# Accumulating scatters in place of gather, add and scatter in a second mixture of experts

**Profile.** One profiled execution on the slowest core, in us unless ns is written; L12 is line 12 of the kernel. 1 busy time (PEld: TensorE's weight loads), 2 busy tenths in 40 slices (PEclk: granted clock), 3 DMA queues, 4 the chain that ended last, 5 costly groups with the idle time before them and its releaser, 6 DMA issues. The chain is left out here.

```text
span 2318.6 us, 35173 instructions
## 1 busy us (share of the span) xinstructions
PE 1997.0 (86%) x10969; PEld 1591.8 (69%) x10970; DVE 1055.3 (46%) x2262; ACT 648.1 (28%) x1204; POOL 638.4 (28%) x767
## 2 busy tenths in 40 slices
PE   6514299985999999999959999999999999389997
PEld 4302188864888888888738878777777787267776
DVE  5528622215777777777535323323222232333333
ACT  1204333334444444444334121211211112011111
POOL 0673211112333333333210010101001010256665
PEclk9757599997999999999979999999999999689999
DMA  5465577753222222222143202303021125667675
GB/s 204 93 203 201 181 241 247 246 169 131 77 88 84 85 85 82 81 81 82 42 132 123 91 34 76 110 1 110 14 96 64 47 109 182 227 191 208 182 205 158
DMA packets 168911, 293.49 MB, mean 127 GB/s; under 512 B 26065, under 2 KB 71314, under 8 KB 167852
## 3 DMA queue, kind: packets, MB, share of 16 engines
q1 hardware_dynamic: 131252, 191.38, 25.9%
q0 software_dynamic: 37568, 100.90, 13.4%
HBM read 165.27 MB, written 138.49 MB: 131 GB/s over the span
## 5 line engine op out<-in xcount | busy, mean ns | idle before, releaser
L796 PE MATMUL ff_ps_g<-ff_hh,arena 128*128 128x512 f32 x1056 | 270.2, 405 | 17.3 <-DMA ff_hh<-h2T 11.6
L796 PE MATMUL ff_acc<-arena,ff_aT 128*128 128x512 f32 x1056 | 260.9, 396 | 0.0
L796 PE MATMUL ff_ps_u<-ff_hh,arena 128*128 128x512 f32 x1056 | 260.3, 395 | 0.0
L1918 DVE TENSOR_TENSOR ff_act<-ff_ps_u,ff_sg 128x512 f32<-128x512 f32 x88 | 60.9, 692 | 419.2 <-PE ff_ps_u L796 350.2
L796 PEld LDWEIGHTS ff_ps_g<-ff_hh,arena 128*128 128x128 f32 x1056 | 197.8, 191 | 66.0 <-issue 21.4
L796 PEld LDWEIGHTS ff_acc<-arena,ff_aT 128*128 128x128 f32 x1056 | 198.5, 188 | 48.2
L796 PEld LDWEIGHTS ff_ps_u<-ff_hh,arena 128*128 128x128 f32 x1056 | 197.9, 187 | 48.5
L796 PE MATMUL e_ps_y<-M,e_xT 128*128 x864 | 217.6, 401 | 1.6 <-issue 0.6
L1693 POOL DMA_INDIRECT slots<-ff_bt,ff_sent x64 | 62.1, 970 | 537.3 <-DVE ff_sent L1907 499.7
L796 PEld LDWEIGHTS e_ps_y<-M,e_xT 128*128 128x128 f32 x864 | 158.9, 189 | 34.4 <-issue 3.2
L796 PE MATMUL ff_acc<-arena,ff_hh 128*128 x624 | 159.3, 404 | 7.4 <-issue 5.3
(11 more groups left out here) (358 smaller groups left out, 3317.4 us busy)
## 6 DMA issues: line engine op xcount, KB each, us to landing
ff_hh<-slots SPq DMA_DIRECT2D x78, 257.0 KB, 3.3
e_xt<-dispatched SPq DMA_DIRECT2D x72, 256.0 KB, 2.7
routed<-e_yt SPq DMA_DIRECT2D x72, 256.0 KB, 2.1
m_store<-M POOLq DMA_DIRECT2D x64, 256.0 KB, 2.8
h2T<-at_h2T SPq DMA_DIRECT2D x32, 512.0 KB, 3.5
ff_hh<-h2T SPq DMA_DIRECT2D x8, 2048.0 KB, 10.2
arena<-m_store SPq DMA_DIRECT2D x8, 2048.0 KB, 8.1
table<-sp_zero SPq DMA_DIRECT2D x4, 2048.0 KB, 18.7
```

The source lines that it names most:

```text
L796: m = pe.matmul(out, lhs[a], rhs[b], start=first and n == 0, stop=last and n == 2)
L1918: dve.tensor_tensor(act_f[:], ps_u[:], sg[:], ALU.mult).then_inc(act_s, 1)
```

**Old kernel.**

- median of 3 runs: 2322.69 us (2322.49 to 2324.3)
- profiled execution, its own time: 2320.28 us
- its span in the trace: 2318.6 us
- TensorE, busy share: 86%
- VectorE: 46%
- ScalarE: 28%
- GpSimd: 28%
- mean DMA rate: 127 GB/s

**Task.**

```python
def _L0_ffn_ref(x, gate_w, W, atoms, expert_atom_weights, importance, mask_idx):
    xt = x.reshape(-1, H)
    logits = jnp.clip(xt @ gate_w.T, -50.0, 50.0)
    top_w, top_idx = jax.lax.top_k(logits, TOP_K)           # TOP_K = 2
    rw = jax.nn.softmax(top_w, axis=-1)
    ...                                                      # W plus each expert's sparse delta
    return out.reshape(B, S, H)

x = x + 0.5 * _L0_ffn_ref(_layernorm(x), ...)
x = x + _L0_attn_ref(_layernorm(x), ...)                     # attention, then a gated feed-forward
x = x + 0.5 * _L0_ffn_ref(_layernorm(x), ...)                # "second experts": the change is here
```

**Change tried.** The adds to `out` are done by the scatter itself, as an indirect DMA with an add; the gather is gone, and VectorE only scales. The copy of the token numbers goes from GpSimd to VectorE, three blocks ahead. At the turn to the second choices only the scatter waits for the earlier ones. The 16 paddings are issued by SyncE and ScalarE, eight each; the rows of the first choices are all scattered ahead of those of the second, and the first load waits for the first choices' rows and paddings alone, and no more for the experts' matrices. In the last span's routing the four turned tiles go to PSUM banks of their own, so that TensorE turns them one after another.

```diff
+        def pad(eng, k, part):
+            for ke in range(k * E + part, (k + 1) * E, 2):
+                row = eng.snap(eng.value_load(pad_i[0:1, ke:ke + 1], min_val=0, max_val=(2 * E - 1) * REGION + TOK))
+                eng.dma_start(slots[bass.ds(row, P), :], slots[SPARE:SPARE + P, :]).then_inc(pads[k], 16)
...
             @block.sync
-                sp.wait_ge(placed, NSP + 1)
+                sp.wait_ge(pad_rows, 1)
                 sp.wait_ge(spare_s, 16)
-                for ke in range(2 * E):
-                    row = sp.snap(sp.value_load(pad_i[0:1, ke:ke + 1], min_val=0, max_val=(2 * E - 1) * REGION + TOK))
-                    sp.dma_start(slots[bass.ds(row, P), :], slots[SPARE:SPARE + P, :]).then_inc(pads, 16)
+                for k in range(2):
+                    pad(sp, k, 0)
                 sp.wait_ge(gone[0], NSP // 2 * 2 * TS * 16)
                 sp.wait_ge(gone[1], (NSP // 2 - 1) * 2 * TS * 16)
-                sp.wait_ge(gone_last, 2 * TS * 16)
-                sp.wait_ge(pads, 32 * E)
                 sp.wait_ge(tab_s, 2)
-                sp.wait_ge(m_in, 16 * E)
+                sp.wait_ge(gone_last[0], TS * 16)
+                sp.wait_ge(pads[0], 16 * E)
                 def load(n, r, q, k):
...
+                    if isinstance(n, int) and n == HALF:
+                        sp.wait_ge(gone_last[1], TS * 16)
+                        sp.wait_ge(pads[1], 16 * E)
                     wait(sp, sent_out[r], q * 16)
...
             @block.gpsimd
-                    for t in range(TS):
-                        for k in range(2):
+                    for k in range(2):
+                        for t in range(TS):
                             pool.indirect_dma_start(slots, ...)
...
-                def gather(n, r, q, k):
...
+                def step(n, r, q, k):
+                    if isinstance(n, int) and n == HALF:
+                        for c in range(RING):
+                            pool.wait_ge(sent_out[c], 16 * ((HALF - 1 - c) // RING + 1))
                     pool.wait_ge(idx_in, n + 1)
-                    pool.sem_inc(ordered, 1)
-                    pool.indirect_dma_start(cur[r], None, out, bass.IndirectOffsetOnAxis(ap=idx[r][:], axis=0),
-                                            bounds_check=TOK - 1, oob_is_err=False).then_inc(cur_in[r], 16)
-
-                def scatter(n, r, q, k):
                     pool.wait_ge(summed, n + 1)
                     pool.sem_inc(ordered, 1)
-                    pool.indirect_dma_start(out, bass.IndirectOffsetOnAxis(ap=idx[r][:], axis=0), cur[r], None,
+                    pool.indirect_dma_start(out, bass.IndirectOffsetOnAxis(ap=idx[r][:], axis=0), cur[r], None, compute_op=ALU.add,
                                             bounds_check=TOK - 1, oob_is_err=False).then_inc(sent_out[r], 16)
...
             @block.scalar
+                act.wait_ge(pad_rows, 1)
+                act.wait_ge(spare_s, 16)
+                for k in range(2):
+                    pad(act, k, 1)
                 act.wait_ge(up_s, NSP * NF)
...
             @block.vector
+                def take_index(n, r, q):
+                    dve.wait_ge(xt_in[r], q * 16 + 16)
+                    wait(dve, sent_out[r], q * 16)
+                    dve.sem_inc(ordered, 1)
+                    dve.tensor_copy(idx[r][:], xt[r][:, D + 1:D + 2].bitcast(I32)).then_inc(idx_in, 1)
+
                 def add(n, r, q, k):
+                    m = n + AHEAD
+                    if not isinstance(n, int) or m < 2 * HALF:
+                        take_index(m, (r + AHEAD) % RING, q + (r + AHEAD) // RING)
                     m = n + 1
                     if not isinstance(n, int) or m < 2 * HALF:
                         take_x_low(m, (r + 1) % RING)
                     dve.wait_ge(y_made, n + 1)
-                    dve.wait_ge(cur_in[r], q * 16 + 16)
                     gate = xt[r][:, D + 2:D + 3] if k == 0 else xt[r][:, 0:1]
-                    dve.scalar_tensor_tensor(out=cur[r], in0=ps_y[r], scalar=gate.bitcast(F32), in1=cur[r],
-                                             op0=ALU.mult, op1=ALU.add).then_inc(summed, 1)
+                    dve.tensor_scalar(cur[r], ps_y[r], gate.bitcast(F32), None, ALU.mult).then_inc(summed, 1)
+                for n in range(AHEAD):
+                    take_index(n, n, 0)
...
             @block.tensor
                 def turn(s, u, t):
+                    final = isinstance(s, int) and s == NSP
...
-                for f in range(3, 10):
-                    route(NSP, 1, f)
+                for t in range(TS):
+                    turn(NSP, 1, t)
+                multiply(NSP, 0)
+                multiply(NSP, 1)
+                turn_back(NSP, 0)
+                turn_back(NSP, 1)
+                count(NSP)
```

More of the change, by code:

```diff
@@ L1490, in feed_forward @@
     RING = 6
-    LEAD = 2
+    AHEAD = 3
     assert 2 * HALF % RING == 0 and HALF % RING == RING // 2
@@ L1551, in feed_forward @@
         idx = [sb(f"idx{r}", [P, 1], I32) for r in range(RING)]
+        last_T = [t[:].rearrange("p (kc n) -> p kc n", kc=KC) for t in acc]
         ps_X = [t[:].rearrange("p (kc n) -> p kc n", kc=KC) for t in (ps_g, ps_u)]
@@ L1559, in feed_forward @@
             sem(n) for n in ("turned", "copied", "multiplied", "taken", "scored", "clipped", "chose", "counted", "placed", "vec"))
-        pads, end, far_s, m_in, spare_s, gone_last, blank, labels, tab_s = (
-            sem(n) for n in ("pads", "end", "far", "m_in", "spare", "gone_last", "blank", "labels", "tab"))
+        end, far_s, m_in, spare_s, blank, tab_s, pad_rows = (
+            sem(n) for n in ("end", "far", "m_in", "spare", "blank", "tab", "pad_rows"))
+        gone_last = [sem(f"gone_last{k}") for k in range(2)]
+        pads = [sem(f"pads{k}") for k in range(2)]
         xt_in = [sem(f"xt_in{r}") for r in range(RING)]
-        cur_in = [sem(f"cur_in{r}") for r in range(RING)]
         sent_out = [sem(f"sent_out{r}") for r in range(RING)]
@@ L1689, in _ @@
                     pool.wait_ge(placed, r + 1)
-                    src, signal = (bt[u], gone[u]) if r < NSP - 1 else (bt[0], gone_last)
-                    for t in range(TS):
-                        for k in range(2):
+                    src = bt[u] if r < NSP - 1 else bt[0]
+                    for k in range(2):
+                        for t in range(TS):
                             pool.indirect_dma_start(slots, bass.IndirectOffsetOnAxis(ap=sent[u][:, k, t:t + 1], axis=0),
-                                                    src[:, t, 1 - k:1 - k + ROW], None).then_inc(signal, 16)
+                                                    src[:, t, 1 - k:1 - k + ROW], None).then_inc(gone[u] if r < NSP - 1 else gone_last[k], 16)
@@ L1695, in _ @@
                 pool.wait_ge(x_out[0], 16 * NSP // 2)
                 pool.wait_ge(x_out[1], 16 * NSP // 2)
-                pool.wait_ge(tab_s, 2)
-                def gather(n, r, q, k):
-                    pool.wait_ge(xt_in[r], q * 16 + 16)
-                    wait(pool, sent_out[r], q * 16)
-                    pool.sem_inc(ordered, 1)
-                    pool.tensor_copy(idx[r][:], xt[r][:, D + 1:D + 2].bitcast(I32)).then_inc(idx_in, 1)
+                def step(n, r, q, k):
+                    if isinstance(n, int) and n == HALF:
+                        for c in range(RING):
+                            pool.wait_ge(sent_out[c], 16 * ((HALF - 1 - c) // RING + 1))
@@ L1713, in scatter @@
                                             bounds_check=TOK - 1, oob_is_err=False).then_inc(sent_out[r], 16)
[L1715 to L1726, removed]
@@ L1727, in _ @@
-                for n in range(LEAD):
-                    gather(n, n, 0, 0)
                 blocks_of(pool, step)
@@ L1751, in take_turned @@
                     wait(act, multiplied, n // 2)
-                    act.copy(xT[:, :, n % 2 * P:(n % 2 + 1) * P], ps_T[:]).then_inc(copied, 1)
+                    bank = ps_T[:] if n < NT - TS else last_T[n % TS]
+                    act.copy(xT[:, :, n % 2 * P:(n % 2 + 1) * P], bank).then_inc(copied, 1)
                 def take_logits(q):
@@ L1940, in _ @@
                 last = counts[:, :, 0]
-                dve.tensor_copy(pad_i[:], last).then_inc(placed, 1)
+                dve.tensor_copy(pad_i[:], last).then_inc(pad_rows, 1)
                 st.chain(dve.tensor_tensor(blocks[:], last, region[:], ALU.subtract))
@@ L1996, in turn @@
                 def turn(s, u, t):
+                    final = isinstance(s, int) and s == NSP
                     wait(pe, normed, s * TS + t - (TS - 1))
-                    wait(pe, copied, s * TS + t - TS)
+                    if final:
+                        pe.wait_ge(added, NSP)
+                    else:
+                        wait(pe, copied, s * TS + t - TS)
                     for kc in range(KC):
-                        op = pe.transpose(ps_T[:, kc, :], rows[1 - u][:, t, kc * P:(kc + 1) * P], cst["ident"][:])
```

(1 more changed line is left out.)

**Effect.** Run time went up by 0.94%.

The changed kernel takes 2344.66 us (median of 4 runs, 2341.46 to 2345.64), the old one beside it 2322.59 us: a ratio of 1.0094, 95% interval 1.008 to 1.0107. It is slower by 22 us, where 2291 us was forecast.

The account below looks back on a forecast made before the run. The prediction took the ring of scatter and load landings as the blocks' next limit after GpSimd, at 3.25 us each. Savings of 16 + 4 + 11 + 1, less 0.6 for the last scatter, made 31 us: 2291 us, range 2280 to 2314.

Parts of the forecast that it names:

- GpSimd's relief: In the 78 blocks, GpSimd, pacing at 3.46 us each, keeps one accumulating scatter of 1.56 us, well below TensorE's 3.17 us.
- The accumulate's landing: In the blocks' ring, the accumulating scatter lands after 4.5 to 5 us, against 3.7 for a plain one.
- The load, put at 3.2: In the blocks' ring, a load lands after 3.2 us, against 3.4 us in the old trace.
- the count of blocks: In the ring, four blocks cover scatter landing, load landing and 5.2 us of other work: (4.6 + 3.2 + 5.2) / 4 = 3.25 us.
- The 16 us that the blocks were to gain: In the second experts' 78 blocks, each block saves 0.21 us, 16 us in all.
- the 4 us forecast at the turn between the choices: At the turn between choices, no more waiting for a first gather saves about 4 us.
- The way to the slower side that the prediction named: In the blocks, a 2 KB-row accumulate landing after 7.5 us makes them 4.0 us, kernel about 2350 us; slower 0.12.
- The handover: From feed-forward stage to second experts: about 11 us saved by the paddings and 1 us by the routing order.
- the paddings on two queues: In the handover, 16 padding copies took 22.00 us to issue on one queue; eight on each of two saves about 11.
- the shorter routing: In the handover, the shorter routing order saves 1 us.
- The sum of 2291 us: Whole kernel: savings of 16 + 4 + 11 + 1 - 0.6 = 31 us give 2291 us; faster 0.84.

**Why the prediction was wrong.**

The main cause of the slower time: in VectorE's queue the index copy of the block three ahead stands in front of the scale of the present block. The copy needs a load, the load needs the one of the six ring buffers whose scatter was issued three blocks earlier, and so one round through DMA covers only three blocks. The round takes 11.7 us, and a block 3.89 us, against 3.52 before. With nothing changed but the copy two blocks ahead in place of three, the round covers four blocks and no longer binds: 2292.96 us, ratio 0.9869 to the kernel before (0.9853 to 0.9886), where the change as made has 1.0094. With four ahead the round covers two blocks, and the kernel takes 2448.63 us.

- **GpSimd's relief** was right. The forecast was that one accumulating scatter per block would leave GpSimd well below TensorE's pace. Such a scatter takes it 1.56 us, as the router's small ones did in the old trace, and in 90 us of the blocks GpSimd waited 43 us for VectorE.
- **The accumulate's landing**, put at 4.5 to 5 us, was right: 4.9 us at the median. The load, put at 3.2, took 3.5.
- **The step that failed** is the count of blocks: the prediction had four blocks cover one scatter landing, one load landing and an estimated 5.2 us of waits, split, matmuls and add. That path goes through TensorE: the index copy holds up the split of the next block, that block's matmuls and then its scale. It exists, but a shorter one was overlooked: the scale of the *present* block, whose matmuls may have long ended, is also behind the copy. That path leaves out the matmuls, and covers three blocks: 4.9 us + 3.5 us + 3.3 us for the issue of the load, the copy, the split's second part, the scale and GpSimd's start (the rest of the measured 11.7), over 3, is 3.9 us where 3.25 was forecast. The landings alone don't explain it: the forecast's path with the measured ones gives (4.9 + 3.5 + 5.2) / 4 = 3.4 us. The 16 us that the blocks were to gain became 28.5 us lost, and the 4 us forecast at the turn between the choices lie within that.
- **The way to the slower side that the prediction named**, an accumulate that lands only after 7.5 us, did not come: the longest landing of the 78 was 6.6 us. The time of about 2350 us that went with it came by another mechanism. The accumulate's longer landing did have a share: with a plain scatter in its place, the add left out and the copy three ahead, the kernel took 2301.16 us. But with two ahead it lands as late (4.9 us), and its blocks take 3.23 us, faster than the plain scatter's 3.33 with three ahead. So the landing made the round long; the order decided that the round was the limit.
- **The handover**, put at 12 us (11 for the paddings on two queues, 1 for the shorter routing), gave less: 6.6 us in the trace, and 8 us (2315.08 against 2323.34 us) with the new handover and the old blocks. The routing gave more than its 1 us, 2.6, so the paddings gave only 4.0. Their issues did shrink from 22 to 11 us, but a padding then landed after 9.6 to 10.7 us (medians of the two queues) instead of 3.8, and the first load, issued 9.4 us earlier, reached TensorE only 8 us later instead of 2.7.
- **The sum of 2291 us** is close to what the change gives with the copy two blocks ahead (2292.96 us), but in part by luck, as the terms differ: in that kernel's trace the blocks gained 22.7 us where 16 + 4 was forecast, and the handover 6.2 us where 12 was.

**What to carry to other kernels.**

In a ring of R buffers, an engine that runs in order and takes something N blocks ahead from the load has put every later instruction of its queue into a round that covers only R - N blocks, if the store that frees a buffer waits for one of them. This follows from the order of the program; the runs show it for R = 6 with N = 3 and N = 4, and with N = 2 the round of four blocks no longer bound. Divide the whole round (store landing, load landing, issues) by that number, and look for the shortest such loop, not for the one through the busiest engine. "Earlier" is not safer: here three ahead instead of two cost 52 us, and four another 104.

**What the runs showed of the hardware.**

- The accumulate costs the DMA engines far more than a plain scatter of the same bytes. From 2100 to 2200 us GpSimd's queue held 52.6% of the 16 engines for 32 accumulating scatters with the copy two ahead, 1.64 us of all engines each; with 31 plain ones it was 16.8%, 0.54 us each: three times as much, for 6.68 and 6.29 MB, and in 4542 against 2400 packets. The Trainium skill's page "Collectives: The Full Stack" (section "The bandwidth ceiling: the fold count and why AG ≠ RS ≠ AR") says of a collective's ReduceScatter that its add costs by a second source read, so that it goes at about half the rate of an AllGather. That is another path than this scatter; here the factor was three in engine time, and no run separates the read from the rest.
- Its landing hardly changed with how full the queues were: 4.9 us at the median with the accumulate's queue at 33.6% (four ahead) and at 52.6% (two ahead), while a plain load of 257 KB went from 2.7 to 3.6 us between the same two runs.
- 16 copies of 257 KB within `slots`, beside 8 scatters, landed after 3.8 us at the median when one queue issued them in 22 us, and after 9.6 and 10.7 us when two queues issued eight each in 11 us.
